# Attention scores made twice, keys by tokens for the exponent, in place of transposing the probabilities

### Which function is being tuned?

```python
# layer 2: self attention, 128 keys       layer 3: cross attention, 120 keys, masked
scores = einsum('bthd,bshd->bhts', q, k) / sqrt(8)
scores = where(attn_mask == 0, -60000.0, scores)      # layer 3 alone
out    = einsum('bhts,bshd->bthd', softmax(scores), v)
```

### What was edited?

The probabilities are no longer transposed. The scores are made a second time with the keys on the partitions (`kf` against masked queries `qm`) straight into `psT`, where eight small bf16 matmuls with `sel4` add the negated maxima; one exponent of 1024 columns goes from `psT` to `pt`. The maxima are split into a high and a low bf16 part on GpSimd, turned by two small transposes, and copied to `nT` by ScalarE. The two scores products of a step, of unit n and of unit n - 3, use the four groups of 32 rows. The cross attention gets a second mask product per unit. Masked copies (`km`, `qm`) move from ScalarE to GpSimd. The scores banks become three single ones, and `psN` is new. The cross attention starts at step 12 and there are 27 steps. The final addition's wait moves from TensorE's end of `front` to the first turned maximum.

```diff
-LATER = UNITS + 2
-STEPS = LATER + UNITS + 6
+LATER = UNITS + 4
+STEPS = LATER + UNITS + 7
+BANKS = 3
 # GpSimd
+            def four_masks(dst, src, nk):
+                return nc.gpsimd.tensor_tensor(
+                    dst, src.rearrange("p (o t) -> p o t", o=1).broadcast_to([P, 4, nk]),
+                    rmask[:].rearrange("p (r o) -> p r o", o=1).broadcast_to([P, 4, nk]), ALU.mult)
+            def split_maximum(g, w, n):
...
+                nc.gpsimd.tensor_tensor(hi, m, onet[:].rearrange("p (a r) -> p a r", a=1).broadcast_to([P, 2, 4]),
+                                        ALU.mult).then_inc(hi_s, 1)
+                gp.wait_ge(hi_s, at(g, "hi_s", i + 1))
+                nc.gpsimd.tensor_tensor(lo, m, hi, ALU.subtract).then_inc(lo_s, 1)
...
+                for b in range(GROUP):
+                    gp.wait_ge(kf_s, at(a, "kf_s", b + 1))
+                    four_masks(km[0][:, b], kf[0][:, b, :], P).then_inc(km_s, 1)
+                    gp.wait_ge(q_s, at(a, "q_s", b + 1))
+                    four_masks(qm[:, b], qg[:, b, :], P).then_inc(qm_s, 1)
 # ScalarE, one unit
-                for r in range(4):
-                    h = n % 2 * HALF + 4 + r
-                    nc.scalar.activation(pr[n % 2][:, 4 + r, 0:nk], psS[n % 2][:, 1, r * nk:(r + 1) * nk],
-                                         ACT.Exp, bias=nm[:, n // 2, h:h + 1])
-                act.wait_ge(sd_s, at(g, "sd_s", i + 1))
-                nc.scalar.activation(pr[n % 2][:, 0:4, 0:nk], sd[n % 2][:, :, 0:nk], ACT.Exp).then_inc(pr_s, 1)
-                            nc.scalar.activation(pt[n % 2][0:nk], psT[0:nk].rearrange(
-                                "p a (h t) -> p (a h) t", t=P), ACT.Copy).then_inc(pt_s, 1)
+                act.wait_ge(st_p, at(g, "st_p", i + 1))
+                if i >= 2:
+                    act.wait_ge(pv_p, at(g, "pv_p", i - 1))
+                nc.scalar.activation(pt[n % 2][0:nk], psT[0:nk].rearrange("p a (h t) -> p (a h) t", t=P),
+                                     ACT.Exp).then_inc(pt_s, 1)
+            def maximum_turned(g, w, n):
...
+                nc.scalar.activation(nT[rows, :], psN[rows, 0:P // 2].bitcast(BF16), ACT.Copy).then_inc(nt_s, 1)
 # VectorE, one unit: one maximum per bank, and the subtraction is gone
-                nc.vector.tensor_tensor(
-                    sd[n % 2][:, :, 0:nk], src[:, 0],
-                    m[:, 0:4].rearrange("p (h o) -> p h o", o=1).broadcast_to([P, 4, nk]),
-                    ALU.add).then_inc(sd_s, 1)
 # TensorE, one unit
-                for h in range(HALF):
-                    last = nc.tensor.transpose(psT[0:nk, h // 4, (h % 4) * P:(h % 4 + 1) * P],
-                                               pr[n % 2][:, h, 0:nk], ident[:])
+            def turn_maximum(g, w, n):
...
+                for a in (2 * (n % 2), 2 * (n % 2) + 1):
+                    last = nc.tensor.transpose(psN[32 * a:32 * a + 32, 0:P // 2].bitcast(BF16), nmp[:, a, :], identb[:])
+            def products(g, w, n, t):
...
+                    if j == 0:
+                        pe.wait_ge(q_s, at(g, "q_s", GROUP))
+                        pe.wait_ge(kf_s, at(g, "kf_s", GROUP))
+                    else:
+                        pe.wait_ge(pt_s, at(g, "pt_s", j))
+                    pe.wait_ge(nt_s, at(g, "nt_s", j + 1))
+                    if w == 1:
+                        for a in range(2):
+                            mm(psT[0:nk, a, :], identb[0:nk, 0:nk], mbigT[0:nk, tb, :].rearrange(
+                                "p (o t) -> p o t", o=1).broadcast_to([nk, 4, P]), stop=False)
+                for a in range(2):
+                    if n is not None:
+                        rows = slice(32 * (2 * half + a), 32 * (2 * half + a) + 32)
+                        if 2 * i + a >= BANKS:
+                            pe.wait_ge(nm_s, at(g, "nm_s", 2 * i + a - 2))
+                        mm(score_bank(w, n, a)[:, 0:4 * nk], qg[rows, b, :], km[w][rows, b, :, 0:nk],
+                           start=w == 0).then_inc(s_p, 1)
+                    if t is not None:
+                        rows = slice(32 * (2 * th + a), 32 * (2 * th + a) + 32)
+                        mm(psT[0:nk, a, :], kf[w][rows, tb, 0:nk], qm[rows, tb, :, :], start=w == 0, stop=False)
+                if t is not None:
+                    for r in range(4):
+                        for a in range(2):
+                            eight = slice(32 * (2 * th + a), 32 * (2 * th + a) + 8)
+                            last = mm(psT[0:nk, a, r * P:(r + 1) * P], sel4[eight, r, 0:nk], nT[eight, :],
+                                      start=False, stop=r == 3)
+                    last.then_inc(st_p, 1)
 # TensorE, attention: one step
+                    for w, n in steps:
+                        products(g, w, n if 0 <= n < UNITS else None, n - 3 if 3 <= n < UNITS + 3 else None)
...
                     for w, n in steps:
-                        if 3 <= n < UNITS + 3:
-                            values(g, w, (TOK, KEYS)[w], n - 3)
+                        if 4 <= n < UNITS + 4:
+                            values(g, w, (TOK, KEYS)[w], n - 4)
 # TensorE, end of front
-                    scores(a, 0, TOK, 0)
-                    if d_ is not None:
-                        pe.wait_ge(y_s, at(d_, "y_s", GROUP))
+                    scores(a)
```

More of the change, by code:

```diff
@@ L166, in build @@
         qg = sb("qg", [P, GROUP, P])
+        qm = sb("qm", [P, GROUP, 4, P])
+        kf = [sb(f"kf{i}", [P, GROUP, P]) for i in range(2)]
         km = [sb(f"km{i}", [P, GROUP, 4, P]) for i in range(2)]
         vz = [sb(f"vz{i}", [P, GROUP, HEADS, VW]) for i in range(2)]
-        kb_c = sb("kb_c", [P, 4])
-        kb_b = sb("kb_b", [P, GROUP, 4])
         nm = sb("nm", [P, GROUP, HEADS])
@@ L175, in build @@
         wres = sb("wres", [P, GROUP, E1])
-        sd = [sb(f"sd{i}", [P, 4, P]) for i in range(2)]
-        pr = [sb(f"pr{i}", [P, HALF, P]) for i in range(2)]
+        nmp = sb("nmp", [P, 4, 32], BF16)
+        nT = sb("nT", [P, P], BF16)
         pt = [sb(f"pt{i}", [P, HALF, P]) for i in range(2)]
@@ L190, in build @@
         hsc = [sb(f"hsc{i}", [P, GROUP * P]) for i in range(2)]
-        psS = [ctx.enter_context(nc.psum_tensor(f"psS{i}", [P, 2, 512], F32)) for i in range(2)]
+        psS = [ctx.enter_context(nc.psum_tensor(f"psS{i}", [P, 512], F32)) for i in range(BANKS)]
         psT = ctx.enter_context(nc.psum_tensor("psT", [P, 2, 512], F32))
@@ L392, in add_bias @@
                                         ALU.add).then_inc(xbs, 1)
-            def attention(g, nxt):
+            def four_masks(dst, src, nk):
[3 more added lines that the diff above has]
+            def split_maximum(g, w, n):
+                b, half = n // 2, n % 2
+                i = w * UNITS + n
+                if w == 0:
+                    gp.wait_ge(nm_s, at(g, "nm_s", 2 * i + 2))
+                else:
+                    gp.wait_ge(nf_s, at(g, "nf_s", n + 1))
+                m = nm[:, b, half * HALF:(half + 1) * HALF].rearrange("p (a r) -> p a r", a=2)
+                hi, lo = nmp[:, 2 * half:2 * half + 2, 0:4], nmp[:, 2 * half:2 * half + 2, 4:8]
+                nc.gpsimd.tensor_tensor(hi, m, onet[:].rearrange("p (a r) -> p a r", a=1).broadcast_to([P, 2, 4]),
+                                        ALU.mult).then_inc(hi_s, 1)
+                gp.wait_ge(hi_s, at(g, "hi_s", i + 1))
+                nc.gpsimd.tensor_tensor(lo, m, hi, ALU.subtract).then_inc(lo_s, 1)
+                if w == 1 and half == 1:
+                    gp.wait_ge(lo_s, at(g, "lo_s", i + 1))
+                    e = ew0[:, b, :].rearrange("p (a r) -> p a r", a=4)
+                    nc.gpsimd.tensor_tensor(e, nmp[:, :, 0:4], nmp[:, :, 4:8], ALU.add).then_inc(ew_v, 1)
+                    gp.wait_ge(ew_v, at(g, "ew_v", 2 * b + 1))
+                    nc.gpsimd.tensor_tensor(ew0[:, b, :], ew0[:, b, :], maskt[:].broadcast_to([P, HEADS]),
+                                            ALU.add).then_inc(ew_v, 1)
@@ new lines, in attention @@
+            def attention(g, nxt):
+                for s in range(STEPS):
+                    for w in range(2):
+                        b = finishing(w, s - w * LATER, 2)
+                        if b is not None:
+                            rstd_batch(g, w, b)
+                    for w in range(2):
+                        if 0 <= s - w * LATER < UNITS:
+                            split_maximum(g, w, s - w * LATER)
+                    if nxt is not None and s == STEPS - 8:
+                        rstd_of(nxt, 0)
+                    if s % 2 == 0 and 10 <= s < 10 + 2 * GROUP:
+                        b = (s - 10) // 2
+                        gp.wait_ge(qc_s, at(g, "qc_s", b + 1))
+                        four_masks(qm[:, b], qg[:, b, :], P).then_inc(qmc_s, 1)
+                    if s == 15:
+                        add_bias(g, 2)
+                    if nxt is not None and s == STEPS - 6:
```

(133 more changed lines are left out.)

242 lines of the change are left out of this document (133 added, 109 removed).

### What did one profiled run look like?

One profiled execution on the slowest core, in us unless ns is written; L12 is line 12 of the kernel. 1 busy time (PEld: TensorE's weight loads), 2 busy tenths in 40 slices (PEclk: granted clock), 3 DMA queues, 4 the chain that ended last, 5 costly groups with the idle time before them and its releaser, 6 DMA issues.

```text
span 2040.4 us, 38599 instructions
## 1 busy us (share of the span) xinstructions
PE 1792.4 (88%) x13060; PEld 1155.5 (57%) x13060; DVE 1392.2 (68%) x3634; ACT 1259.9 (62%) x2944; POOL 196.9 (10%) x382
## 2 busy tenths in 40 slices
PE   3789989899898989889899998989989889898988
PEld 2456566565555656456565655656556565555655
DVE  2577676776767767676776767667667776767664
ACT  1655756667575665757567566665757657575663
POOL 1010010101001010010101101010010100102010
PEclk9899998999989899998999999899999999999998
DMA  3000000000000000000000000000000000000000
GB/s 115 4 1 21 0 0 20 0 20 0 0 20 0 20 0 0 20 0 20 0 20 0 0 20 0 20 0 0 20 0 20 0 20 0 0 20 0 6 1 6
DMA packets 36504, 21.05 MB, mean 10 GB/s; under 512 B 10985, under 2 KB 35713, under 8 KB 36225
## 3 DMA queue, kind: packets, MB, share of 16 engines
q1 hardware_dynamic: 36480, 20.76, 3.8%
HBM read 16.56 MB, written 4.19 MB: 10 GB/s over the span
## 4 chain that ended last, share of the span: by engine, by line
issue 82%; POOL 7%; PE 6%; ACT 1%; DVE 1%; POOLq 1%; SPq 1%; DMA 0%; DVEq 0%; ACTq 0%
PE psS L934 4%; POOL rstd L385 3%; POOL XB L390 3%; POOL ve L383 1%; PE psT L1094 1%; SPq L325 0%; PE psO L934 0%; DMA mo_b<-in_mo_b 0%; POOL ve L373 0%; ACT km L588 0%; PE psT L934 0%; PE psX L934 0%; ACT pr L539 0%; DVE nm L775 0%; POOLq L384 0%
## 5 line engine op out<-in xcount | busy, mean ns | idle before, releaser
L775 DVE TENSOR_REDUCE nm<-psS 128x8 f32<-128x1024 f32 (+1 forms) x256 | 303.9, 1187 | 125.3 <-PE psS L934 125.3
L470 ACT ACTIVATE pt<-psT 128x1024 f32<-128x1024 f32 (+1 forms) x256 | 263.4, 1029 | 162.2 <-PE psT L1094 160.8
L934 PE MATMUL psS<-km,qg 32*128 32x480 f32 (+1 forms) x1024 | 307.2, 680 | 39.8 <-ACT pr L542 34.5
L539 ACT ACTIVATE pr<-psS,nm 128x120 f32<-128x120 f32 (+1 forms) x1024 | 289.7, 378 | 69.0 <-DVE nm L780 65.5
L1094 PEld LDWEIGHTS psT<-ident,pr 128*120 128x120 f32 (+1 forms) x2048 | 249.2, 150 | 122.1 <-issue 107.1
L934 PEld LDWEIGHTS psS<-mo_w,hsc 128*128 128x128 f32 x2048 | 264.4, 191 | 78.2 <-issue 68.9
L1094 PE MATMUL psT<-ident,pr 128*120 128x128 f32 (+1 forms) x2048 | 303.8, 297 | 4.2 <-ACT pt L470 4.2
L934 PE MATMUL psS<-XD,mo_w 128*128 128x512 f32 x512 | 285.4, 653 | 16.9 <-ACT hid L441 14.8
L441 ACT ACTIVATE hid<-psS,mo_b 128x512 f32<-128x512 f32 x256 | 174.3, 687 | 190.2 <-PE psS L934 189.8
L934 PE MATMUL psS<-mo_w,hsc 128*128 128x128 f32 x2048 | 268.8, 276 | 0.0
L830 DVE TENSOR_TENSOR hsc<-psS,hid 128x512 f32<-128x512 f32 x256 | 174.8, 688 | 119.2 <-PE psS L934 116.3
(11 more groups left out here) (174 smaller groups left out, 2372.5 us busy)
## 6 DMA issues: line engine op xcount, KB each, us to landing
X<-in_x SPq DMA_DIRECT2D x16, 256.0 KB, 3.6
out_x<-X SPq DMA_DIRECT2D x16, 256.0 KB, 2.3
ctx_in<-in_ctx SPq DMA_DIRECT2D x16, 240.0 KB, 3.3
msk_in<-in_mask SPq DMA_DIRECT2D x16, 240.0 KB, 3.4
mo_w<-in_mo_w SPq DMA_DIRECT2D x2, 1024.0 KB
ff_w<-in_ff_w SPq DMA_DIRECT2D x1, 768.0 KB
sel<-in_sel SPq DMA_DIRECT2D x1, 512.0 KB
xa_w<-in_xa_w SPq DMA_DIRECT2D x1, 256.0 KB
```

Of the source, the lines that this page charges most:

```text
L470: nc.scalar.activation(pt[n % 2][0:nk], psT[0:nk].rearrange("p a (h t) -> p (a h) t", t=P), ACT.Copy).then_inc(pt_s, 1)
L539: nc.scalar.activation(pr[n % 2][:, 4 + r, 0:nk], psS[n % 2][:, 1, r * nk:(r + 1) * nk], ACT.Exp, bias=nm[:, n // 2, h:h + 1])
L775: nc.vector.tensor_reduce(m.rearrange("p (a h) -> p a h", a=2), src, AX_X, ALU.max, negate=True).then_inc(nm_s, 1)
L934: return nc.tensor.matmul(out, lhsT, rhs, start=start, stop=stop, **kw)
```

### How fast was the old version?

| | before |
|---|---|
| time, median of 3 runs (us) | 2038.87 (2035.48 to 2039.83) |
| profiled execution: its own time, span (us) | 2042.25, 2040.4 |
| TensorE matmul busy (us, share) | 1792.4, 88% |
| VectorE busy | 1392.2, 68% |
| ScalarE busy | 1259.9, 62% |
| GpSimd busy | 196.9, 10% |
| mean granted TensorE clock | 0.944 |

### Faster or slower?

Slower: a run takes 21.5% more time than it did.

| | before | after |
|---|---|---|
| time, median of 4 runs (us) | 2037.17 (2033.32 to 2039.83) | 2474.18 (2459.45 to 2494.35) |
| ratio, 95% interval | | 1.215 (1.206 to 1.225) |
| profiled execution: its own time, span (us) | 2042.25, 2040.4 | 2482.38, 2480.6 |
| TensorE matmul busy (us, share) | 1792.4, 88% | 2104.0, 85% |
| VectorE busy | 1392.2, 68% | 1283.1, 52% |

A forecast was written before the change was run, and what follows sets the result against it. The prediction took TensorE to bound the kernel: about 55 us more TensorE work, less 70 us of waits, plus 64 us for added steps, made it about 50 us slower, 2088 us, with a range of 2005 to 2190 us.

The forecast's parts named there:

- 304 us removed, 358 us added: TensorE: probability transposes go; second mask product 72.9, small products 115, turned maxima some 30, second scores 140 us come.
- the 55 us of the prediction: TensorE: net extra work after removed transposes and added products, about 55 us more.
- the scores of two units in four row groups at 1.3 us: Attention scores: four row groups together take 1.3 us against 1.06 us for two; with unpaired calls, 140 us more.
- the eight small products of a unit at 0.45 us: TensorE, each attention unit: eight small bf16 products take about 0.45 us, 115 us over 256 units.
- the first of the three conditions: Attention scores, case for faster: four row groups run in the 1.06 us of two, and 40 us fall away.
- fall to half their price: Small products, case for faster: they overlap in their row groups to half their price, and 60 us fall away.
- the added steps: Attention pipeline, case for faster: the output side fills the thin steps, and 50 us fall away.
- 70 us of waits: Waits that go: scores for the exponents (34.5 us) and the context query for `psO` (38.6 us), about 70 us.
- 64 us for thinly filled steps: Attention pipeline: three more steps, with thin ones between the two attentions, cost some 4 us a group, 64 us.
- The loop through `psT`: Single `psT` buffer: products, small products and the 1.05 us exponent take near 3.0 us, as long as the step before.
- The direction: Whole kernel: slower by over 0.2%, chance 0.68; faster by over 0.2%, chance 0.27; within 0.2%, chance 0.05.
- its whole sum of 50 us: Whole kernel: 55 us of work less 70 us of waits plus 64 us of new steps, about 50 us slower.

### Why was the prediction wrong?

**The main cause of the outcome, +437 us, is TensorE's clock.** With only seven of the eight transposes of each unit left out of the kernel before, and nothing added, the granted clock fell from 0.944 to 0.769 and the time rose from 2033 to 2189 us, although 266 us of TensorE's busy time were taken away (seven eighths of 303.8). With the transposes replaced by matmuls of 32 rows that take about as long at full clock (1.2 us for 1.02 us), the kernel before took 2423 us at 0.757. And with eight transposes per unit, whose results nobody reads, put into the changed kernel, its clock rose from 0.821 to 0.914; its time did not fall (2592 us), because the transposes cost more than the clock gave back. In the changed kernel the clock is 0.77 over one group's attention steps, where before had 0.94. The transposes look like pure overhead of the softmax, but with them the attention steps run mostly at 2.4 GHz, and what is left without them runs much of the time at 1.2 GHz. That it is the scores on 32 rows and the values with 32 columns that do not hold the clock is likely, but was not tested one by one.

**The step that failed** was the one that counted TensorE's work at a fixed rate: 304 us removed, 358 us added, each priced at the durations of before. Those durations hold only while the clock stays, and the prediction never asked whether it would; no term of the sum and no part of the range up to 2190 us stood for a lower clock. Of the 440 us between the two profiled spans, the half clock accounts for some 300 us: TensorE's busy time at half clock rose from 209 to 802 us.

**The work, on the other hand, was sized too high.** With the busy time at half clock counted half, TensorE's work grew by about 15 us, against the 55 us of the prediction. The prediction priced the scores of two units in four row groups at 1.3 us, and they took 0.97 us at full clock, which over 160 such calls is the difference of some 50 us. It priced the eight small products of a unit at 0.45 us, as half of a transpose's 0.128 us each, which would be 0.51 us; they took 0.43 us. So the first of the three conditions under which the change was to win, four row groups as cheap as two, did come true, while the small products did not fall to half their price and the added steps were not free. It did not help: at half clock, where much of the attention ran, the same four products take 1.9 us.

**The waits were the second miss.** The prediction took 70 us of waits off and added 64 us for thinly filled steps. TensorE's idle time rose from 248 to 377 us, by 129 us. The steps were sized well: the kernel before with the later start alone, 26 steps for the change's 27, took 49 us more, and its idle time rose by 28 us. But for the 70 us of waits that were to go, others came: 73 us for the exponent on the single `psT`, in front of the second scores and their mask; 18 us for the copy of the turned maxima; 24 us for ScalarE's copy of `XT`, in front of the turning. The loop through `psT` had been foreseen, at 3.0 us a step, but no time was put in the sum for it. These waits were read from the trace, not tested alone.

**What the prediction did not have at all** is some 3 us a group in `front`, about 45 us over the kernel, which lies partly in that idle time. In the trace part of it stands as a collision that was not foreseen: GpSimd's masked copies of the context keys run beside VectorE's first scaling of the mixed weights. Rows of VectorE, the kernel before and then after:

```profile
L914 DVE TENSOR_SCALAR wc<-ff_w,wgt 128x384 f32<-128x384 f32 x64 | 22.4, 413 | 0.0
```

```profile
L952 DVE TENSOR_SCALAR wc<-ff_w,wgt 128x384 f32<-128x384 f32 x64 | 63.6, 1053 | 0.0
```

In the timelines of VectorE and GpSimd after, four such instructions take 3.99 us while four copies on GpSimd take 4.17 us:

```profile
1257.24 3.99 DVE L952 TENSOR_SCALAR wc<-ff_w,wgt 128x384 f32<-128x384 f32 x4
```

```profile
1256.86 4.17 POOL L418 TENSOR_TENSOR km<-kf,rmask 128x480 f32<-128x480 f32 x4 [17.66 <-ACT kf L631]
```

The slower scalings add 41 us to VectorE over the kernel, and the expert products in that stretch wait for VectorE (23.8 us over the kernel, in front of the products of `mp` with `sel`). That this is what `front` lost was read from the trace, not tested alone. The Trainium skill, "GPSIMD Engine Reference", section 8, Key points, says that GpSimd shares its SBUF interfaces with VectorE and contends with VectorE instructions in a 2-port performance mode or with two SBUF inputs; the 413 ns that became 1053 ns agree, though the trace does not show the mode. The other three scalings of the same size went from 610 to 620 ns only, but they are no counterexample: in the group shown they run from 1261.76 us on, and from 1262.13 to 1274.51 us GpSimd does nothing.

**The direction**, slower, was right, but hardly for the prediction's reasons: its whole sum of 50 us is about a ninth of the loss, and two thirds come from the clock, which it did not consider. That the sign was right is for the most part luck.

### What carries over to other kernels?

Before a change removes or thins work on TensorE, look at what remains in that stretch: matmuls of few rows or few columns may not hold 2.4 GHz by themselves, and then the same work takes up to twice as long (here 1.9 us for 0.97 us). Multiply the span by the mean granted clock for each kernel first: what that product grew by (here 111 us) is not the clock, and the rest of the loss (here some 320 us) is about what the clock cost. Then look at TensorE's idle time, which the product counts as work: here it grew by 129 us, and the work itself hardly at all. A cheap test is to leave the removed instruction out and put nothing in its place; if the kernel becomes slower, the instruction did more than its own job.

### What did the runs show of the hardware?

- TensorE's busy share does not tell its clock: with seven of eight transposes left out, four stretches of 5 us in a row, each with TensorE busy for 5.00 of 5.00 us, stood at 0.50. The Trainium skill, "TensorE: Matmul & The Clock Gate", Part 1, "What's actually happening", says that the clock is set by how busy TensorE has been; with busy as the profile counts it, these rows differ, and the measurement decides.
- The kind of work moved the clock both ways. Eight 128x128 float32 transposes per unit put into the changed kernel took it from 0.821 to 0.914; float32 matmuls on 32 rows in the same places took it to 0.725. The Trainium skill, "TensorE: Matmul & The Clock Gate", Part 4, "PE-mode transpose", says that transposes do not count as busy for the clock in the same way; in these runs float32 transposes raised the clock, and the measurement decides. The trace lists them as matmuls with `ident` and does not show whether that mode was on. Which property of the work it is (rows, columns, type or data) was not separated; in the two kernels without the transposes the values also read other data.
- Four row groups run together in the time of two: 0.97 us for four float32 products of 512 columns on 32 rows, 1.06 us for two, both at full clock.
- More of the idle work changed the clock and hardly the time: half the idle transposes gave a clock of 0.852 and 2583 us, all of them 0.914 and 2592 us (two executions of each, 2565 to 2602 us and 2589 to 2595 us). Between the two, the clock repaid nearly all of the added work.
